# Layer norm, attention and a ternary feed-forward on eight cores: TensorE work of the attention stretch re-tiled to 64 by 64, with the softmax denominators added up on VectorE

## The diff under test

All TensorE work of the attention stretch is cut into tiles of 64 rows by 64 columns. The upper half of the rows and the lower half run separate lists of "beats" (two matmuls of 512 columns in each half): S scores of one head, c one of the eight chunks of a unit over half of its rows, P a probability product over half of the keys, D a denominator product. A key chunk has six beats, two chunks of each item have eight. The lower half of a unit follows its upper half by 9 beats or more, and units rotate over banks 5, 6 and 7. Probability tiles lie in a ring of 8 chunks; VectorE adds two chunks to two chunks in 128 by 2048 (four of these sums per item) and then adds three of the four together (two more), in all 32 items; the raw products of the first 7 items are gone. One product of ones per item gives the denominators in all 64 rows of each head, in bank 4 after the numerators have left it, so the copies on VectorE that joined and spread denominators go. NPOOL, the number of items whose sums go to GpSimd, is 0. The reductions of absolute weights are cut in two, and slots of some units shift by one to two.

```diff
-PR = 6
-TR = 6
-NRAW = 7
+PR = 8
+TR = 4
+NPOOL = 0
+LAG = 9
-THR_SLOT = (23, 56)
-FFN_FROM = 25
+THR_SLOT = (23, 58)
+FFN_FROM = 27
-        slot[8 * i - 3] = ("Q", i)
+        slot[8 * i - 4] = ("Q", i)
-BANK = [6 + i % 2 if i < NATT else (i - NATT) % 8 for i in range(len(UNITS))]
+BANK = [6 + i % 2 if i < NPRE else 5 + (i - NPRE) % 3 if i < NATT else (i - NATT) % 8
+        for i in range(len(UNITS))]
+def beats(t):
+    i, j = divmod(t, KC)
+    one, two, three = "Sccccc", "ScccPP", "SccPPP"
+    if (i == 0 and j < 2) or (i > 0 and j in (2, 5)):
+        return one, one
+    if i > 0 and j == 3:
+        return "Sccccccc", "SccDDDDc"
+    if i > 0 and j == 4:
+        return "SccDDDDc", "Sccccccc"
+    pv = three if i > 0 and 6 <= j <= 13 else two
+    return (one, pv) if j % 2 == 0 else (pv, one)
...
     def tensor_program(e):
+        def half(u, c, row):
+            out = bank(BANK[U_OF[u]])
+            rows = slice(row, row + 64)
...
+            if row == 64 and c == 0:
+                e.wait_ge(p_uu, UPPER_AT[u])
+            for q in range(2):
...
+                mm = e.matmul(out[64 * q:64 * q + 64, :], stationary, moving, start=(row == 0 and c == 0),
+                              stop=(row == 64 and c == 7), tile_position=(row, 64 * q))
...
+        def scores(k, hh):
...
+            for q in range(2):
+                col = kc * 128 + 64 * q
+                mm = e.matmul(out[64 * q:64 * q + 64, :], kb[hp % 2][rows, col:col + 64], rhs,
+                              start=True, stop=True, tile_position=(64 * hh, 64 * q))
...
+        def pv(k, row):
...
+            if row == 64:
+                if kc == 0 and itp >= 1:
+                    e.wait_ge(a_ln, itp)
...
+                e.wait_ge(a_exp, k + 1)
+            if first and row == 64 and kc > 0:
+                e.wait_ge(p_pv, k)
+            if first and row == 0:
+                e.wait_ge(p_pl, k + BATCH[k])
...
+        def den(itp, d, row):
+            if row == 64 and d == 0:
+                e.wait_ge(v_n, itp + 1)
+                if itp >= NPOOL:
+                    e.wait_ge(v_b, 2 * (itp - NPOOL + 1))
...
+                wait_quad_sum(e, 4 * itp + 3)
...
+        for t in range(NHP):
+            du, dl = 0, 0
+            for up, lo in zip(*beats(t)):
...                            # the beat of the upper half, then that of the lower half
     def scalar_program(e):
+        def exps(k):
+            b = 1024 * (k % 2)
+            e.wait_ge(p_s, k + 1)
+            if k >= PR:
+                e.wait_ge(p_pv, k - PR + 1)
+                wait_quad_sum(e, (k - PR) // 4)
...
     def vector_program(e):
+        def quad_sum(m):
+            p = 4096 * (m % 2)
+            if m >= TR:
+                e.wait_ge(p_d, m // 4)
+            e.wait_ge(a_exp, 4 * m + 4)
+            e.tensor_tensor(out=tt[m % TR][:], in0=pt[:, p:p + 2048], in1=pt[:, p + 2048:p + 4096],
+                            op=ALU.add).then_inc(v_a, 1)
+        def more_sum(itp, n):
+            wait_quad_sum(e, 4 * itp + n)
+            if n == 2:
+                e.wait_ge(v_b, 2 * (itp - NPOOL) + 1)
+            e.tensor_tensor(out=tt[0][:], in0=tt[0][:], in1=tt[n][:], op=ALU.add).then_inc(v_b, 1)
...
+        for t in range(NHP + 1):
+            itp, j = divmod(t, KC)
+            for u in DONE_IN.get(t - 1, []):
+                if u not in ON_ACT:
+                    out_of_psum(u)
+            if j == 2 and itp >= 1:
+                numerators(itp - 1)
+            if t % 4 == 0 and t >= 4 and not on_pool(t // 4 - 1):
+                quad_sum(t // 4 - 1)
+            if j == 10 and itp >= NPOOL:
+                more_sum(itp, 1)
+            if j == 14 and itp >= NPOOL:
+                more_sum(itp, 2)
+            if j == 9 and itp >= 1:
+                attended(itp - 1)
+            for i in GAM_AT.get(t, []):
+                absolute_sum(i)
+            for n in QZ_AT.get(t, []):
+                quantise(n)
```

More of the change, by code:

```diff
@@ L25 @@
 NGAM = F * D // (128 * 2048)
-ARENA = 206816
+ARENA = 212800
 XR = 4
-PR = 6
-TR = 6
-NRAW = 7
+PR = 8
+TR = 4
+NPOOL = 0
+LAG = 9
 QR = 4
@@ L77, with on_pool @@
 LASTF2 = [("F2", NQ - 1, dc, ts) for dc in range(DC) for ts in range(TS)]
-BANK = [6 + i % 2 if i < NATT else (i - NATT) % 8 for i in range(len(UNITS))]
+BANK = [6 + i % 2 if i < NPRE else 5 + (i - NPRE) % 3 if i < NATT else (i - NATT) % 8
+        for i in range(len(UNITS))]
 ON_ACT = {u for u in TAIL if u[0] == "F1"} | set(LASTF2)
+def beats(t):
[9 more added lines that the diff above has]
+    return (one, pv) if j % 2 == 0 else (pv, one)
+DONE_IN = {}
+_c = -LAG
+for _t in range(NITP * KC):
+    for _b in beats(_t)[1]:
+        if _b == "c":
+            if 0 <= _c < 8 * NGR and _c % 8 == 7 and SLOT[_c // 8] is not None:
+                DONE_IN.setdefault(_t, []).append(SLOT[_c // 8])
+            _c += 1
+LOWER_LEFT = range(_c, 8 * NGR)
+DONE_AFTER = [SLOT[c // 8] for c in LOWER_LEFT if c % 8 == 7 and SLOT[c // 8] is not None]
+DONE_HP = {u: t for t in DONE_IN for u in DONE_IN[t]}
+BATCH = {}
+_k = 0
+for _t in range(NITP * KC):
+    _p = beats(_t)[1].count("P")
+    if _p:
+        BATCH[_k] = _p
+    _k += _p
+BATCH[_k] = NITP * KC - _k
+assert BATCH[_k] == 2
+UPPER_AT = {u: n + 1 for n, u in enumerate(u for u in SLOT if u is not None and u[0] != "THR")}
+def on_pool(m):
+    return m // 4 < NPOOL and m % 4 != 3
+POOL_SUM = {m: n + 1 for n, m in enumerate(m for m in range(4 * NITP) if on_pool(m))}
+VEC_SUM = {m: n + 1 for n, m in enumerate(m for m in range(4 * NITP) if not on_pool(m))}
 EV_AT = {}
@@ L99, in quant_after @@
     return f // 4 + 2 if f % 4 == 1 and f // 4 + 2 < NQZ else None
-STAGE = []
[L104 to L112, removed]
+QZ_AT = {}
+for _t in range(NITP * KC):
+    for _u in DONE_IN.get(_t, []):
+        if _u == ("THR", 0):
+            QZ_AT.setdefault(_t + 1, []).append(0)
+            QZ_AT.setdefault(_t + 4, []).append(1)
+        if _u in F_OF and quant_after(F_OF[_u]) is not None:
+            QZ_AT.setdefault(_t + 2, []).append(quant_after(F_OF[_u]))
+NHP = NITP * KC
+STAGE = []
+for _t in range(NHP):
+    STAGE += [("gam", i) for i in GAM_AT.get(_t, [])]
+    STAGE += [("qz", n) for n in QZ_AT.get(_t, [])]
+QZ_AFTER = [quant_after(F_OF[u]) for u in DONE_AFTER if u in F_OF and quant_after(F_OF[u]) is not None]
+QZ_AFTER = [n for t in sorted(QZ_AT) if t >= NHP for n in QZ_AT[t]] + QZ_AFTER
+STAGE += [("qz", n) for n in QZ_AFTER]
 for _u in TAIL:
@@ L157, in build_nc @@
     o += 4 * T
-    pt = [at(o + 2048 * i, 1024, BF16) for i in range(PR)]
+    pt = at(o, 1024 * PR, BF16)
     o += 2048 * PR
-    tt = [at(o + 2048 * i, 1024, BF16) for i in range(TR)]
-    o += 2048 * TR
+    tt = [at(o + 4096 * i, 2048, BF16) for i in range(TR)]
+    o += 4096 * TR
     wq = at(o, 1024, BF16)
@@ L164, in build_nc @@
     o += 4096
[L165 to L168, removed]
+    lnd = at(o, 512, F32)
+    rcp = at(o + 2048, 512, BF16)
+    o += 3072
     o_xr = o_att + 2048 * (ER + 4)
@@ L199, in build_nc @@
     o += 32
[L200 to L205, removed]
+    gred = at(o, 4 * NGAM, F32)
+    o += 256
+    gsum = [at(o + 4 * i, 1, F32) for i in range(2)]
+    thr = [at(o + 8 + 4 * i, 1, F32) for i in range(2)]
+    thrn = [at(o + 16 + 4 * i, 1, F32) for i in range(2)]
+    o += 24
     onesf = at(o, 128, F32)
     o += 512
-    ipwt, sge, sgp, sig, epsT = [at(o + 32 * i, 1, F32) for i in range(5)]
-    o += 160
+    ipwt, sge, sgp, sig, epsT = [at(o + 4 * i, 1, F32) for i in range(5)]
+    o += 24
     bst = [at(o + 64 * i, 12, F32) for i in range(2)]
     o += 128
[L212 to L217, removed]
+    bmv = [at(o + 8 * i, 2, F32) for i in range(2)]
+    lnv = [at(o + 16 + 4 * i, 1, F32) for i in range(2)]
+    rsd = [at(o + 24 + 4 * i, 1, F32) for i in range(2)]
+    o += 32
+    ones64 = at(o, 64, BF16)
+    o += 128
     assert o <= ARENA, o
@@ L278, in wait_out_of_psum, with wait_quad_sum @@
             e.wait_ge(a_u, max(on_a))
+    def wait_quad_sum(e, m):
+        if on_pool(m):
+            e.wait_ge(g_a, 4 * POOL_SUM[m])
+        else:
+            e.wait_ge(v_a, VEC_SUM[m])
     def sync_program(e):
@@ L333, in tensor_program, with operands, begin @@
     def tensor_program(e):
[L334 to L347, removed]
+        def operands(u):
+            if u[0] in ("K", "Q"):
+                ts = u[2] if u[0] == "K" else u[1] % TS
+                return wk if u[0] == "K" else wq, [xn[:, c * T + ts * 512:c * T + (ts + 1) * 512] for c in range(DC)]
+            ts = u[3]
+            if u[0] == "F1":
+                return wz[F_OF[u] // 4 % QR], [xn[:, c * T + ts * 512:c * T + (ts + 1) * 512] for c in range(DC)]
+            return wz[F_OF[u] // 4 % QR], [h[:, c * T + ts * 512:c * T + (ts + 1) * 512] for c in range(FCQ)]
+        def begin(u):
             i = U_OF[u]
-            out = bank(BANK[i])
-            strips = NPRE <= i < NATT
             before = [j for j in range(i) if BANK[j] == BANK[i]]
@@ L353, in unit @@
```

(264 more changed lines are left out.)

136 lines of the change are left out of this document (52 added, 84 removed).

## What the kernel has to compute

```python
def reference(x, Wq, Wk, Wv, w, W1, b1, W2, b2):            # x: (8, 2048, 1024)
    xn = layernorm(x)
    q, k, v = heads(xn @ Wq.T), heads(xn @ Wk.T), heads(xn @ Wv.T)   # 16 heads of 64
    a = einsum('bhqd,bhkd->bhqk', q, k) * 64 ** -0.5
    a = softmax(a * pmask)        # 1 inside a block of 8 of each 64 tokens, sigmoid(w) elsewhere
    s = einsum('bhqk,bhkd->bqhd', a, v)
    Q1, Q2 = ternary(W1), ternary(W2)       # clip(round(W / (mean|W| + 1e-5)), -1, 1)
    f = relu(xn @ Q1.T + b1) @ Q2.T + b2    # hidden width 4096
    return x + s * silu(f)
```

## The kernel as it stood

| what | value |
|---|---|
| time, median of 3 (lowest to highest) | 970.68 us (969.03 to 970.88) |
| profiled execution: its time, its span | 970.67 us, 969.1 us |
| spans of the 8 cores; granted TensorE clock | 964.2 to 969.1 us; 0.998 to 1.000 |
| busy: TensorE, VectorE, ScalarE, GpSimd | 930.9, 759.0, 627.4, 27.5 us |
| chain that ended last | PE 90%, DVE 4%, DMA 3%, issue 2%, ACT 1% |
| 120 to 240 us: PE, DVE, ACT busy | 114.72, 102.07, 84.30 us of 120 |
| 240 to 480 us: PE, DVE, ACT busy | 237.47, 201.23, 178.21 us of 240 |
| exponential, 128x1024 (L560) | 512 of 1021 ns |
| a unit out of PSUM with bias and relu (L667) | 96 of 746 ns |
| quantising one weight block (L697, then L702) | 64 of 748 + 1284 ns |

### Its profile

How to read it: one execution, slowest core, us unless ns; L and a number is a source line. 1 busy time by engine, 2 the same in 40 slices (tenths; PEclk the granted TensorE clock), 3 DMA queues, 4 the chain that set the end, 5 groups by cost and what they waited for, 6 DMA issues and landing times.

```text
span 969.1 us, 32593 instructions; the slowest of 8 cores (964.2 to 969.1 us)
## 1 busy us (share of the span) xinstructions
PE 930.9 (96%) x12524; PEld 379.9 (39%) x12524; DVE 759.0 (78%) x1095; ACT 627.4 (65%) x739; POOL 27.5 (3%) x54
## 2 busy tenths in 40 slices
PE   1999999999999999999999999999999999999997
PEld 0443333333334333333333333333333333444443
DVE  3768879996788888888888887888888888742578
ACT  1666776776777777777777777777777776033322
POOL 0000000000000000000000000000000000100500
PEclk9999999999999999999999999999999999999999
DMA  8588796763110121121112110211110111532694
GB/s 200 154 226 254 237 303 201 229 228 110 35 45 25 34 57 46 45 46 32 38 46 45 47 46 24 51 41 46 36 46 24 46 46 46 164 119 66 189 315 170
DMA packets 30710, 100.71 MB, mean 104 GB/s; under 512 B 3680, under 2 KB 3680, under 8 KB 30304
## 3 DMA queue, kind: packets, MB, share of 16 engines
q1 hardware_dynamic: 20800, 75.56, 24.7%
q0 software_dynamic: 5152, 14.68, 7.2%
q10 hardware_dynamic: 4608, 8.39, 2.3%
HBM read 96.52 MB, written 8.39 MB: 108 GB/s over the span
## 4 chain that ended last, share of the span: by engine, by line
PE 90%; DVE 4%; DMA 3%; issue 2%; ACT 1%; DVEq 0%; ACTq 0%; SPq 0%; POOLq 0%
PE PS L342 40%; PE PS L338 15%; PE PS L472 14%; PE PS L456 13%; PE PS L371 3%; PE PS L490 2%; PE PS L413 2%; DMA arena<-wvb 2%; DMA arena<-xP 1%; PE PS L394 1%; ACT arena L560 1%; DVE arena L718 1%; DVE arena L683 0%; DVE arena L707 0%; DVE arena L713 0%
## 5 line engine op out<-in xcount | busy, mean ns | idle before, releaser
L560 ACT ACTIVATE arena<-PS 128x1024 bf16<-128x1024 f32 x512 | 496.0, 1021 | 197.4 <-PE PS L456 197.4
L342 PE MATMUL PS<-arena 128*32 128x512 bf16 x7552 | 448.6, 379 | 1.1 <-DVE arena L667 1.1
L342 PEld LDWEIGHTS PS<-arena 128*32 128x32 bf16 x7552 | 203.2, 97 | 204.2 <-issue 1.8
L456 PE MATMUL PS<-arena 64*128 64x512 bf16 x1024 | 155.7, 381 | 2.8 <-ACT arena L560 2.6
L472 PE MATMUL PS<-arena 128*32 128x512 bf16 x2048 | 157.6, 384 | 0.2 <-DVE arena L707 0.2
L338 PE MATMUL PS<-arena 128*128 128x512 bf16 x672 | 151.3, 379 | 0.0
L713 DVE TENSOR_TENSOR arena<-arena 128x1024 bf16<-128x1024 bf16 x200 | 136.2, 681 | 0.4 <-ACT arena L560 0.4
L702 DVE SCALAR_TENSOR_TENSOR arena<-arena 128x1024 bf16<-128x1024 f32 x64 | 82.2, 1284 | 34.4 <-PE PS L338 25.0
L338 PEld LDWEIGHTS PS<-arena 128*128 128x128 bf16 x672 | 65.6, 98 | 79.5 <-issue 0.7
L667 DVE TENSOR_SCALAR arena<-PS,arena 128x512 bf16<-128x512 f32 x96 | 71.5, 746 | 19.1 <-PE PS L342 18.2
L718 DVE TENSOR_TENSOR arena<-arena 128x1024 bf16<-128x1024 bf16 x100 | 69.1, 691 | 7.8
(11 more groups left out here) (51 smaller groups left out, 447.3 us busy)
## 6 DMA issues: line engine op xcount, KB each, us to landing
arena<-w1b SPq DMA_DIRECT2D x16, 1024.0 KB, 7.4
arena<-w1b SPq DMA_DIRECT2D x32, 512.0 KB, 3.8
arena<-w2b SPq DMA_DIRECT2D x16, 1024.0 KB, 7.4
arena<-w2b SPq DMA_DIRECT2D x32, 512.0 KB, 3.5
arena<-xP SPq DMA_DIRECT2D x16, 512.0 KB, 4.8
arena<-xT POOLq DMA_DIRECT2D x32, 256.0 KB, 10.5
outT<-arena ACTq DMA_DIRECT2D x32, 256.0 KB, 4.7
arena<-wvb POOLq DMA_DIRECT2D x2, 1024.0 KB, 15.9
```

The costliest lines, as they stand in the source:

```text
L342: mm = e.matmul(out[32 * q:32 * q + 32, :], stationary[:, c * 128 + 32 * q:c * 128 + 32 * q + 32], moving[c], start=(first and c == 0), st ...
L456: mm = e.matmul(bank(b + hh), kb[hp % 2][rows, kc * 128:(kc + 1) * 128], rhs, start=True, stop=True, tile_position=(64 * hh, 0))
L560: e.activation(out=pt[gi % PR][:], in_=PS[:, b:b + 1024], func=AF.Exp, scale=0.125, bias=-4.0).then_inc(a_exp, 1)
```

## On the chip

Run time went up by 2.1%.

The change makes the kernel slower: 990.86 us (median; 989.24 to 992.78) against 970.51 us, a ratio of 1.0212 with a 95% interval of 1.0201 to 1.0224.

A forecast was written before the change was run, and what follows sets the result against it. TensorE was taken to set the pace in the attention stretch, with VectorE becoming the limit in the early items. The terms were 970.7 - 36 + 8 + 18 + 4 = 965 us, range 946 to 987.

The forecast's parts named there:

- TensorE saves its changes of tiling, 0.25 us per group of two key chunks: Attention stretch: of 2.81 us per group, twelve steps take 2.56 us and two changes of tiling 0.25 us, which go.
- Four 64 by 64 tiles overlap like four strips, 0.213 us a step: Attention items: if the tiles overlap like four concurrent 512-column strips, 100 beats of 0.213 us make an item 21.3 us.
- Later items: minus 36 us by the beats: Items after the first seven: 23.2 us each before, 21.3 us after, saving about 36 us.
- Later items: plus 8 us for stalls: Later items: 8 us taken back, for VectorE some 85% busy in lumps and banks to empty within one or two microseconds.
- Early stretch: 18 us lost, as VectorE becomes the limit: First seven and a quarter items: VectorE's work, with 52 us for 43 sums, makes some 175 us into 193 us.
- Tail and ends: 4 us lost, to a unit more and half-filled TensorE at the ends: Tail and ends of the kernel: a unit more in the tail and drained halves lose another 4 us.
- The strongest other side, at 985 us: VectorE late throughout: TensorE stops a microsecond per later item, early items cost 15 us more; about 985 us; slower had 0.34.

## Review

### Why the prediction was wrong

The forecast was 965 us, faster, with up to 987; measured were 990.86 us, slower. The main cause of the outcome is the early stretch: in the first seven items VectorE also reduces the weights for the thresholds, and with the probability sums added it has 180.5 us of work in 116 key chunks that took 174 to 176 us before (then 148.0 us of work). They now take 193 to 198 us on the eight cores. The old kernel with nothing changed but the place of those sums goes from 970 to 1004.8 us, and the changed kernel with those sums cut short from 990.9 to 971.5 us. The gain that should have paid for this, 28 us in the later items, did not come: it was 3.3 us.

- *TensorE saves its changes of tiling, 0.25 us per group of two key chunks.* Right, but for the size: with the step that both traces show, 0.216 us, the twelve steps of a group of 2.81 us are 2.59 us, and its two changes cost 0.22 us. Afterwards the beats (one step of four matmuls) follow each other without a gap. The Trainium skill, "TensorEngine Tiling (Array Packing)", section "Key Properties", says that a change of tiling mode drains TensorE; the trace agrees, with those 0.22 us.
- *Four 64 by 64 tiles overlap like four strips, 0.213 us a step.* The overlap holds; the step is 0.216 us in both kernels, so that an item, a pair of heads with 512 queries, has 21.6 us of beats and not 21.3. Over the later items that is some 7 us. The prediction took the step from the durations of two groups of matmuls; the distance between starts gives it directly. The Trainium skill, "TensorE: Matmul & The Clock Gate", section "Wait — 56ns, not 53.3ns?", has 215.7 ns between the starts of 512-column matmuls at 2.4 GHz; the trace agrees, with 0.216 us at a granted clock of 1.00.
- *Later items: minus 36 us by the beats.* The size came out by luck. Its own figures, 23.2 less 21.3 us over 25 items, give 47 us and not 36; the measured ones, 23.15 less 21.6 us over the 23.9 items from the ninth on, give 37.
- *Later items: plus 8 us for stalls.* Here the prediction failed. The mechanism was named (VectorE's work comes in lumps, and banks must be emptied in time) but priced at 8 us; it costs about 34 us, some 29 of them at unit evictions, the copies that empty a unit's PSUM bank. Some 20 of them come from the order of VectorE's list: with quantisations and one sum of each item moved to other places in it, and nothing else, these items take 529.4 instead of 549.3 us, and the time falls from 990.9 to 972.0 us. The other 14 us stayed, and what would remove them is open. The prediction went by VectorE's average load, which it put at 85% and which measured 74% there, where it had to lay each eviction's deadline beside what stands ahead of it in the list: a quantisation takes 2.2 us from its first instruction to the end of its second, and at one such place, in item 12, the eviction behind it had 1.5 us from the end of its unit's last matmul (391.7 us) to the point where TensorE needed the bank again (393.2 us).
- *Early stretch: 18 us lost, as VectorE becomes the limit.* Right in direction, and in size with some luck: 193 us were forecast, 193.2 to 197.7 measured. The terms themselves came out (a sum over 2048 columns takes 1.22 us, 1.2 were forecast; all groups add up to 191.5 us). But the records of consecutive VectorE instructions overlap, so that it is busy for only 180.5 us on the slowest core; the forecast took it as never idle, and 17.2 us of idle time, 9.7 of them ahead of the first sums in wait for ScalarE and TensorE, make up for that. The last 4 us of the slowest core go with the granted clock (half for 13.6 us there, never on the cores with 193.2 and 193.8 us), which no term of the forecast had.
- *Tail and ends: 4 us lost, to a unit more and half-filled TensorE at the ends.* Right in size: 3.2 us. The unit more is there (680 weight loads of the full array in place of 672; its eight matmuls are some 1.7 us at 0.216 us each); what the rest is stays open.
- *The strongest other side, at 985 us.* It was this case in kind, late evictions stopping TensorE by a microsecond in every later item; measured were 1.4 us per item. Its other half, 15 us more in the early items, did not come (3 us more). Its 985 us is not the sum of its terms: 25 us in place of the 8 for stalls, and 15 more, make 997.

By terms: 970.5 - 3 (later items, forecast -28) + 21 (early, forecast +18) + 3 (forecast +4) is 991.5 us. With both costs taken away (the list in the new order, and the early sums cut to 32 of 2048 columns), the re-tiled kernel runs in 948.5 us, so that much of the gain forecast from the tiling does exist: its later items take 529 us where the kernel before takes 552.6, 23 of the 36 us. That run leaves most of the early sums out, so it is a bound and not a version.

### What to carry to other kernels

When TensorE's work gets denser, the engines that empty its banks get less time: write down, for each eviction, when its unit is done, when the bank is needed again, and what stands ahead of it in the evicting engine's list. An average load, 74% in these items, says nothing about that; moving the quantisations and one sum of each item within the list was worth 20 us here. And work moved to an engine is priced in the stretch where this engine is fullest: the 51 us of sums that came to the first seven items, where VectorE was already busy for 148 of 176 us, cost about 20 us.

### What was not expected of the hardware

In the early stretch, while DMA moves about 200 GB/s, TensorE's queue stops now and then for 1 to 3 us with no semaphore to wait for. In the kernel before there was one stop over 0.9 us on two of the cores and none on the others; in the re-tiled kernel there were 1 to 5 (0.9 to 7.3 us per core), and with the early sums cut short 4 to 8 (4.8 to 17.9 us). With that stretch's loads cut down as well, from 214 to 52 GB/s on the slowest core, 0 to 2 were left (0 to 3.1 us). After the traffic, from 270 us to the end of the attention stretch, there were none in any of the eight traces.

The traces speak for a wait for the kernel's own instructions. On each core all these stops lie a multiple of 256 TensorE instructions apart, and each ends 0.9 to 1.6 us after a 16 KB packet of the instruction queue has landed. After the early stretch the re-tiled kernel passes the same marks without a stop, where the last packet had landed 4.0 us before (median). They do not set the early stretch of the changed kernel: the core with most of them (five, 7.3 us) takes 193.8 us for it, the slowest one (one stop, 2.4 us) 197.7. How the traffic delays the packets was not shown.
